# Two plain pairs in place of three at the head of a residual LoRA kernel, with a new order of work in the first seven-product pair

### Which function is being tuned?

```python
def _L0_cond_ref(x, adapter_ids, base_weight, base_bias, lora_A_w, lora_B_w):
    result = jnp.einsum('bsd,od->bso', x, base_weight) + base_bias
    A = lora_A_w[adapter_ids]
    Bw = lora_B_w[adapter_ids]
    h = jnp.einsum('bsd,brd->bsr', x, A)
    lora_out = jnp.einsum('bsr,bor->bso', h, Bw)
    result = result + lora_out
    return result.astype(x.dtype)
x = x + _L0_cond_ref(x, itok_B_6_15, L0_cond_base_weight, ...)
```

### What does the change do?

PLAIN goes from 3 to 2, so pair 2 is done with seven products. TensorE multiplies 18 times a tile of ones into a bank whose content is not used, before its first product; the first right group is no longer taken in 128-column panels. A plain pair waits for each tile of x by itself and takes `lora` of the pair before at other places. In pair 2 the right halves come before the left ones, and the two h products (`left_edges`) before `left_mains`. VectorE and ScalarE have orders of their own for this pair (`first_pair`, and the branch in `one_pair`), and SyncE issues x and A earlier. The groups of statements of `one_pair` are now small functions with the same content.

```diff
-PLAIN = 3
+PLAIN = 2
 WBUFS = 4
+FILLERS = 18
...
-            one_pair(PLAIN, 1, PLAIN // 2, True, True)
+            one_pair(PLAIN, 0, PLAIN // 2, True, True)
+            one_pair(PLAIN + 1, 1, PLAIN // 2, True, True)
...
-            load_adapters(0, 0, True)
-            load_adapters(0, 1, True)
+            chosen = [[adapters(0, t) for t in range(2)]]
+            for t in range(2):
+                load_a(0, t, chosen[0][t], True)
+            for t in range(2):
+                load_b(0, t, chosen[0][t], True)
+            load_x(1, 0)
+            load_x(1, 1)
...
+            load_a(2, 1, chosen[2][1])
             write_b(1, 0)
             write_b(1, 1)
+            load_b(2, 0, chosen[2][0])
+            load_b(2, 1, chosen[2][1])
             read_b(1, 0)
             read_b(1, 1)
             store(0, 0, 0)
             store(0, 0, 1)
-            load_adapters(2, 0)
-            load_adapters(2, 1)
...
             difference(PLAIN, PLAIN % 2, None)
...
+            keep_h_low(0, 0)
+            high_b(0, 0, True)
+            high_b(0, 1, True)
+            high_x(1, 1, 0, False)
+            high_x(1, 1, 1, False)
             act.wait_ge(own_ready, 5)
             act.wait_ge(ones_set, 1)
-            keep_h_low(0, 0)
             high_h(0, 0)
-            high_x(1, 1, 0, False)
-            high_b(0, 0, True)
-            high_b(0, 1, True)
+            keep_h_low(0, 1)
...
-            keep_second(2, 0)
+            high_a_again(2)
 
             def one_pair(p, b, i, one_more, two_more):
                 act.wait_ge(p1_done, p - PLAIN + 1)
                 act.wait_ge(stored[0][b], 16 * i)
                 nc.scalar.copy(res[:, b, 0, 0:HALF], prod[0][:, :]).then_inc(p1_kept, 1)
+                if isinstance(p, int) and p == PLAIN:
+                    high_b(p, 0)
+                    high_b(p, 1)
+                    keep_h_low(p, 0)
+                    high_h(p, 0)
+                    keep_h_low(p, 1)
+                    spread_rest(p, 0)
+                    high_h(p, 1)
+                    spread_rest(p, 1)
+                    high_x(p + 1, 1 - b, 0)
+                    high_x(p + 1, 1 - b, 1)
+                    high_a(p + 1, 0)
+                    high_a(p + 1, 1)
+                    high_a_again(p + 1)
+                    high_b(p + 1, 0)
+                    high_b(p + 1, 1)
+                    return
...
-                if t == 0 and g == 0:
-                    for n in range(2):
-                        one_panel(n)
-                else:
-                    pe.wait_ge(w_high_ready, 2 * g + 2)
-                    for k in range(KT):
-                        multiply(right[t][:, cols], xh[:, 0, t, k, :], wh[:, k, high], first=g == 0 and k == 0)
-                    pe.wait_ge(xl_ready, t + 1)
-                    for k in range(KT):
-                        multiply(right[t][:, cols], xl[:, t, k, :], wh[:, k, high])
+                pe.wait_ge(w_high_ready, 2 * g + 2)
+                for k in range(KT):
+                    multiply(right[t][:, cols], xh[:, 0, t, k, :], wh[:, k, high], first=g == 0 and k == 0)
+                pe.wait_ge(xl_ready, t + 1)
+                for k in range(KT):
+                    multiply(right[t][:, cols], xl[:, t, k, :], wh[:, k, high])
...
-            def plain_pair(p, b, at_right):
-
-                pe.wait_ge(xh_ready, 2 * p + 2)
-                if p > 1:
-                    pe.wait_ge(first_ready, p - 1)
-                    pe.wait_ge(second_ready, p - 1)
-                plain_right_high(p, b, 0)
-                at_right(0)
-                plain_right_low(p, 0)
-                at_right(1)
-                plain_right_high(p, b, 1)
-                plain_right_low(p, 1)
+            def plain_pair(p, b, after_right_high, after_right):
+
+                for t in range(2):
+                    pe.wait_ge(xh_ready, 2 * p + t + 1)
+                    if p > 1:
+                        pe.wait_ge((first_ready, second_ready)[t], p - 1)
+                    plain_right_high(p, b, t)
+                    if t == 1:
+                        after_right_high()
+                    plain_right_low(p, t)
+                after_right()
...
+            pe.wait_ge(s1_filled, 1)
+            pe.wait_ge(x_is_turned, 1)
+            for _ in range(FILLERS):
+                multiply(prod[0][:, :], s1[:, 0, :], s1[:, 0:HALF // P, :], first=True, last=True)
             pe.wait_ge(xh_ready, 1)
...
-            plain_pair(1, 1, lambda t: lora(0, t))
-            plain_pair(2, 0, lambda t: None)
+            plain_pair(1, 1, lambda: lora(0, 0), lambda: lora(0, 1))
...
+            def all_rights(p, b):
+                pe.wait_ge(first_ready, p)
+                pe.wait_ge(second_ready, p)
+                for t in range(2):
+                    for k in range(KT):
+                        right_high(b, t, k)
...
-                for t in range(2):
-                    pe.wait_ge(xl_ready, 2 * p + t + 1)
-                    pe.wait_ge(a_ready, 2 * p + t + 1)
-                    if t == 1:
-                        pe.wait_ge(ah_by_t4, seven)
-                        if first:
-                            pe.wait_ge(t4_ready, 2)
-                    pe.wait_ge((left_kept, second_ready)[t], p)
-                    for k in range(KT):
-                        main_low(SKEW, t, wh if t == 0 else t4, H1_AT if t == 0 else Q, k)
-                        mm = edge_low(SKEW, t, wh if t == 0 else t4, H1_AT if t == 0 else Q, k)
-                    mm.then_inc(xl_used[t], 1)
-                for t in range(2):
-                    for k in range(KT):
-                        mm = edge_high(SKEW, b, t, k)
-                    mm.then_inc(h_done[t], 1)
-                    for k in range(KT):
-                        main_high(SKEW, b, t, k)
-                pe.wait_ge(first_ready, p)
-                for t in range(2):
-                    for k in range(KT):
-                        right_high(b, t, k)
+                if first:
+                    all_rights(p, b)
+                    for t in range(2):
+                        left_lows(p, b, t, seven)
+                        left_edges(p, b, t)
+                    for t in range(2):
+                        left_mains(b, t)
+                else:
+                    for t in range(2):
+                        left_lows(p, b, t, seven)
+                    for t in range(2):
+                        left_edges(p, b, t)
+                        left_mains(b, t)
+                    all_rights(p, b)
...
+            nc.vector.memset(s1[:, :, :].bitcast(F32), 1.0).then_inc(s1_filled, 1)
             turn_x(0, 0, True)
...
-            turn_x(1, 0)
-            turn_h(0, 0)
             turn_b(0, 0, True)
             turn_b(0, 1, True)
+            turn_x(1, 0)
+            turn_x(1, 1)
+            low_b(0, 0, True)
+            low_b(0, 1, True)
+            turn_h(0, 0)
+            low_x(1, 1, 0)
             dve.wait_ge(own_ready, 5)
             low_h(0, 0)
-            low_b(0, 0, True)
-            low_b(0, 1, True)
-            turn_x(1, 1)
-            low_x(1, 1, 0)
...
             second_table(0)
             turn_x(2, 0)
             turn_x(2, 1)
+            turn_h(1, 0)
             second_table(1)
-            turn_h(1, 0)
-            fourth_table(0)
             low_h(1, 0)
             turn_h(1, 1)
-            fourth_table(1)
+            third_table(0)
             low_h(1, 1)
-            low_x(2, 0, 0)
+            third_table(1)
+            sums(2, 0, False)
             turn_a(2, 0)
             turn_a(2, 1)
-            low_x(2, 0, 1)
             low_a(2, 0)
             low_a(2, 1)
...
+            def first_pair(p, b):
+
+                sum_of_two(b, 1, 1)
+                fourth_table(0)
+                sum_of_three(b, 1)
+                sums_with_p5(b, 1)
+                low_x(p, b, 0)
+                fourth_table(1)
+                low_x(p, b, 1)
+                turn_b(p, 0)
+                turn_b(p, 1)
+                low_b(p, 0)
+                low_b(p, 1)
+                turn_h(p, 0)
+                dve.wait_ge(xl_ready, 2 * p + 2)
+                turn_x(p + 1, 0)
+                low_h(p, 0)
+                turn_h(p, 1)
+                turn_x(p + 1, 1)
+                low_h(p, 1)
+                turn_a(p + 1, 0)
+                turn_a(p + 1, 1)
+                sums(p + 1, 1 - b, True)
+                turn_b(p + 1, 0)
+                turn_b(p + 1, 1)
+                low_a(p + 1, 0)
+                low_a(p + 1, 1)
+                low_b(p + 1, 0)
+                low_b(p + 1, 1)
+                add_first_left(p, b)
+                add_first_right(p, b)
+                add_second(p, b)
+                low_x(p + 1, 1 - b, 0)
+                low_x(p + 1, 1 - b, 1)
+                dve.wait_ge(xl_ready, 2 * p + 4)
...
+            def one_pair(p, b, i, one_more, two_more):
+                seven = p - PLAIN + 1
```

(132 more changed lines are left out.)

### What does the profiler show before the change?

How to read it: one execution, slowest core, us unless ns; L and a number is a source line. 1 busy time by engine, 2 the same in 40 slices (tenths; PEclk the granted TensorE clock), 3 DMA queues, 4 the chain that set the end, 5 groups by cost and what they waited for, 6 DMA issues and landing times.

```text
span 742.4 us, 14666 instructions
## 1 busy us (share of the span) xinstructions
PE 718.5 (97%) x4168; PEld 644.8 (87%) x4168; DVE 551.1 (74%) x1013; ACT 356.2 (48%) x1175; POOL 156.6 (21%) x111
## 2 busy tenths in 40 slices
PE   3999996999999999999999999999999999999997
PEld 3979985999888899988899988889998889999886
DVE  4988857778877777887777887777788777788752
ACT  3366445454455545445545445554544554544543
POOL 5300221212222121222121222212122212122210
PEclk9999998999999999999999999999999999999999
DMA  9756647566765556666556576555767655666431
GB/s 205 168 182 190 194 145 218 164 183 173 204 194 171 166 151 193 188 199 184 171 158 178 174 205 195 171 167 148 198 184 200 185 169 161 175 176 203 144 128 57
DMA packets 124006, 130.33 MB, mean 176 GB/s; under 512 B 13393, under 2 KB 107602, under 8 KB 123986
## 3 DMA queue, kind: packets, MB, share of 16 engines
q1 hardware_dynamic: 123986, 130.10, 61.6%
HBM read 79.70 MB, written 50.33 MB: 175 GB/s over the span
## 4 chain that ended last, share of the span: by engine, by line
PE 90%; DVE 3%; ACT 2%; SPq 2%; DMA 1%; issue 1%; POOL 0%; DVEq 0%; ACTq 0%
PE prod L618 28%; PE right L618 26%; PE main L618 18%; PE edge L618 17%; ACT h_stat L500 1%; DVE t L939 1%; DMA w_raw<-in_L_cond_base_weight 1%; DMA b_raw<-in_L_cond_lora_B_w 0%; DVE s L847 0%; SPq L271 0%; SPq L262 0%; DMA b_moving<-b_bounce 0%; SPq L246 0%; DVE s L841 0%; DVE xl L832 0%
## 5 line engine op out<-in xcount | busy, mean ns | idle before, releaser
L618 PE MATMUL prod<-t,s 128*128 128x512 f32 x696 | 162.7, 389 | 0.0
L618 PEld LDWEIGHTS prod<-t,s 128*128 128x128 f32 x696 | 130.6, 188 | 27.5 <-DVE res L1046 0.4
L451 POOL TENSOR_TENSOR s<-xl,s 128x1024 fp32r<-128x1024 f32 x29 | 69.7, 2404 | 399.9 <-PE right L618 388.9
L618 PE MATMUL right<-wh,xh 128*128 128x512 f32 (+2 forms) x520 | 122.5, 388 | 11.6 <-ACT wh L513 11.6
L618 PEld LDWEIGHTS right<-wh,xh 128*128 128x128 f32 x520 | 96.1, 194 | 28.7 <-issue 11.6
L500 ACT CAST h_stat<-h_high 32x32 fp32r<-32x32 f32 x512 | 110.4, 216 | 7.2
L442 POOL TENSOR_TENSOR s<-xh 128x1024 fp32r<-128x1024 f32 x29 | 71.1, 2453 | 146.6 <-PE prod L618 93.7
L490 ACT COPY h_low<-edge 128x32 f32<-128x32 f32 x64 | 11.8, 185 | 145.5 <-PE edge L618 145.1
L823 DVE STREAM_TRANSPOSE x_turned<-x_raw 128x1024 f32<-128x1024 f32 x64 | 75.7, 1218 | 5.3 <-DMA x_raw<-in_x 5.3
L618 PE MATMUL edge<-wh,xh 128*128 128x288 f32 (+1 forms) x512 | 78.9, 296 | 0.0
L470 ACT CAST xh<-x_turned 128x1024 fp32r<-128x1024 f32 x64 | 67.4, 1053 | 21.7 <-DVE x_turned L823 19.5
(11 more groups left out here) (87 smaller groups left out, 1061.3 us busy)
## 6 DMA issues: line engine op xcount, KB each, us to landing
x_raw<-in_x SPq DMA_DIRECT2D x256, 128.0 KB, 3.3
out<-res SPq DMA_DIRECT2D x64, 512.0 KB, 3.0
b_moving<-b_bounce SPq DMA_DIRECT2D x192, 128.0 KB, 3.1
b_bounce<-b_split SPq DMA_DIRECT2D x64, 256.0 KB, 2.3
a_raw<-in_L_cond_lora_A_w SPq DMA_DIRECT2D x128, 64.0 KB
b_raw<-in_L_cond_lora_B_w SPq DMA_DIRECT2D x128, 64.0 KB, 1.9
w_raw<-in_L_cond_base_weight SPq DMA_DIRECT2D x16, 128.0 KB, 3.9
w_raw<-in_L_cond_base_weight SPq DMA_DIRECT2D x8, 256.0 KB, 8.2
```

Source lines behind the costliest of these rows:

```text
L451: nc.gpsimd.tensor_tensor(s4[:, :, :], xl[:, 0].bitcast(F32), s2[:, :, :].bitcast(F32), ALU.subtract).then_inc(s4_ready, 1)
L618: return nc.tensor.matmul(bank, stationary, moving, start=first, stop=last, skip_group_check=True)
```

### How long did it take before?

| | before |
|---|---|
| median of three runs | 743.91 us (743.29 to 744.13) |
| the profiled execution, its own time | 744.22 us |
| its span | 742.4 us |
| PE busy | 718.5 us (97%) |
| DVE busy | 551.1 us (74%) |
| ACT busy | 356.2 us (48%) |
| POOL busy | 156.6 us (21%) |
| DMA | 130.33 MB, mean 176 GB/s |
| granted TensorE clock, 110 to 120 and 120 to 130 us | 0.79 and 0.87 (1.00 up to 110 us) |
| PE begins pairs 0, 1, 2, 3, 4 at | 11.62, 44.04, 69.36, 93.91, 123.52 us |

### Faster or slower?

Run time went up by 0.93%.

The changed kernel takes 750.83 us (749.43 to 751.12) against 743.60 us in the same runs: a ratio of 1.0093, with an interval of 1.0075 to 1.0110, so 7 us slower. The profiled execution has a span of 749.3 us.

The account below looks back on a forecast made before the run. TensorE is busy for 97% of the span, but VectorE is nearly full in the changed stretch; its about 8 us of added work eats TensorE's early gains, with the loop unchanged: forecast 745.3 us, range 737.5 to 750.

Parts of the forecast that it names:

- Slower, by VectorE's queue: Converted pair: seven products save TensorE about 2.6 us, VectorE pays about 8 us before pair 3's awaited sum; slower 0.47.
- The start 3 to 4 us earlier: At the kernel's start, filler work and whole 256-column groups let pair 1 begin 3 to 4 us before 44.04 us.
- Pair 3's first sum near 107 us: VectorE's sum that frees pair 3's fourth product, at 99.04 us before, comes near 107 us after about 8 us more work.
- A wait of some 7 us in pair 3: TensorE waits some 7 us in pair 3 in place of the old 5.65 us, and restarts slowly.
- Pair 3 ends near 124 to 127 us: With about 17 us of products behind its sum, pair 3 ends near 124 to 127 us against 123.5 before.
- The strongest way to the other side, 733 us with a VectorE that keeps up: VectorE loses little in waits and pair 3 flows: 3.5 + 2.6 + 6.9 us come off less small waits; faster 0.33.

### Why was the prediction right in direction and wrong in size?

The main cause: ahead of pair 4 VectorE's queue sets the pace. Up to the sum that TensorE waits for in pair 3 (its first sum), VectorE was busy for 90.7 us in place of 78.8 us and idle for about as long as before. Of these 11.9 us, 7.7 us are work that the change adds, and 4.2 us are time in which VectorE's passes waited for passes of GpSimd, three times about 2.1 us in place of once. When GpSimd's passes of pairs 2 and 3 were cut to an eighth, the kernel took 743.56 us in place of 750.83 us; when only VectorE's work was cut by about 6.5 us, 744.20 us; with both, 738.75 us against 743.01 us of the kernel before. So either cut takes back about the whole loss of 7 us. The cut of VectorE's work is not just the added work: about 4.2 us of it are table passes that the kernel before has too.

- **Slower, by VectorE's queue: right.** The prediction said that a pair turned from plain to seven products saves TensorE 2.6 us and costs VectorE about 8 us, and that this decides. The added work measured 7.7 us, and TensorE waits for it. The 2.6 us were read from the kernel before; no run measures them by themselves.
- **The start 3 to 4 us earlier: it came, and the lead was lost.** Pair 1 began at 39.89 in place of 44.04 us, but pair 2 only 2.5 us earlier, and it then waited 2.10 us for a sum of VectorE. Put alone on the kernel before, the filler products and the wider first group began pair 1 1.55 us earlier and left the time as it was, 743.39 us. What the other 2.6 us of the lead are worth alone is not shown.
- **Pair 3's first sum near 107 us: this is the step that failed.** It came at 111.47 us, 12.4 us later than the 99.04 us of before, not 8. The work in VectorE's queue was sized by passes of 1.22 us, timed where GpSimd did not run beside them; waiting for GpSimd was put at nothing. Three passes took 3.28 to 3.41 us, one such pass was already there before, so two times about 2.1 us were missing: 99.04 + 8 + 4.2 = 111.2 us. The trace of before had this in it, a sum of 3.30 us beside a GpSimd pass of 3.43 us.
- **A wait of some 7 us in pair 3: near, but not alone.** It was 5.90 us. The prediction left out the waits in the converted pair 2: 2.10 us for the sum s2, 1.59 us for a low part of x, 3.23 us for B through DRAM. Pair 2 took 99.56 - 66.83 = 32.7 us instead of the 21.9 us that its products were priced at; 6.9 us of this are these waits, and some 3 us are the slow clock behind them. Behind the first wait the granted clock was 0.50 from 72 to 74 us, behind the last one 0.50 from 96 to 98 us, the lower of its two levels (1.2 of 2.4 GHz). There 24 and 8 weight loads took 6.95 and 3.23 us, where 5.40 us (in the kernel before) and 1.82 us are usual.
- **Pair 3 ends near 124 to 127 us: missed, by the late sum.** It ended at 130.46 us, 19.0 us behind its first sum. The prediction had 17 to 20 us for that stretch, so what moved the end is that the sum came at 111.47 and not at 107 us. The loop behind took 618.8 us, as before, which the prediction said.
- **The strongest way to the other side, 733 us with a VectorE that keeps up:** with GpSimd's passes and VectorE's work both cut, the kernel took 738.75 us. TensorE's gains are there once VectorE keeps up, though that kernel leaves work out, and waits of 2.37 us for the sum and 3.34 us for h_stat (h, spread by ScalarE) stayed.

What stays open: whether a better order could keep all of the work and still gain. Moving pair 3's first sum ahead of pair 2's additions gave 0.5 us, since its wait came back mostly at h_stat (3.46 us). Starting GpSimd's passes later gave 4.5 us and kept all the work, at 746.28 us still slower than the kernel before. ScalarE's order was not varied: close ahead of pair 3's first sum VectorE idled 3.53 us, because ScalarE formed the high part of pair 3's x only behind its copies of h, although the first half of that x was transposed some 5 us earlier. The same idle time stands in every kernel in which an edit of VectorE or GpSimd was tried on the change. Nor was the conversion of pair 2 run with the old orders, so what the new orders are worth by themselves is not shown.

### What carries over to other kernels?

When work moves from the busiest engine to the one that feeds it, price the feeder's whole queue up to the point where the busiest engine waits, and look in the trace for passes of the same form that take longer than their usual time, and for what runs beside them. Keep passes of GpSimd away from those passes of VectorE with two SBUF inputs that the busiest engine waits for: here a later start of GpSimd's passes made the kernel 4.5 us faster, although 4.0 of 6.3 us of hold-ups only moved to other passes. A head start on an engine that soon waits for its feeders can be worth nothing: here 1.55 us at the start left the time as it was.

### What did the runs show of the hardware?

VectorE passes with two SBUF inputs and GpSimd passes took turns by whole instructions: the held VectorE pass ended 1.08 us after GpSimd's in all three places (3.28, 3.41 and 3.29 us in place of 1.22 us), for TENSOR_TENSOR as for SCALAR_TENSOR_TENSOR. With GpSimd's passes cut to an eighth of the columns it ended 1.08 and 1.09 us after them, so the held time followed the length of GpSimd's pass. GpSimd's own pass grew from 2.4 to 4.37 us behind a VectorE table pass of 2.28 us. Transposes did not do this, as the timeline of the changed kernel shows: the GpSimd pass keeps its 2.39 us beside transposes of A and B and an addition with one input out of PSUM (the banks that TensorE writes).

```profile
112.04 0.87 DVE L874 STREAM_TRANSPOSE a_turned<-a_raw 128x128 f32<-128x128 f32 x4
...
112.70 2.39 POOL L444 TENSOR_TENSOR s<-xh 128x1024 fp32r<-128x1024 f32 x1 [1.35 <-ACT xh L473]
112.84 0.65 DVE L1074 TENSOR_TENSOR res<-prod,res 128x512 f32<-128x512 f32 x1
113.41 1.11 DVE L887 STREAM_TRANSPOSE b_turned<-b_raw 128x256 f32<-128x256 f32 x2
```
